# One transformer block with a rebuilt prologue: how the first four tiles, the FP4 weights and the fifth tile's input are ordered

## The edit

The prologue's gate products use the split form of the loop: high and low halves of weight and input, three F32R matmuls per channel block. The weights are split when they are transposed, the high half by ScalarE and the low half by VectorE; the input of every tile is split likewise, into one pair of buffers (h_hi, h_lo). The input is transposed and modulated by channel blocks (four 128x512 activations a tile) where it was by row blocks (sixteen 128x128). The FP4 words are loaded behind the first tile and ahead of the gate weights and the modulation weights, and their groups are spread over the tiles by a new list. Tile 4's transposes, modulation and split move from the end of the prologue into chunks 0 and 1 of FFN tile 0, and its four gate products, with the scans and tails beside them, from chunks 0 and 1 to chunks 2 and 3. The row of the residual's second gain (GB) is made last, and the first gain is clamped after its transpose. The diff is cut to its core; removed lines of the old step list are left out.

```diff
-        dq_banks = [ups] + yps[0:2]
-        xT_banks = yps[2:4]
+        dq_banks = [ups, yps[0]]
+        xT_first, xT_banks = yps[1:4] + bank[0:1], yps[1:4]
+        gw_banks = [gps, bank[1]]
+        pair = [bank[1], bank[0]]
...
+        MODS = [CA, SA, GA, CB, SB, GB]
+        MOD_T = [0, 1, 2, 3, 4]
+        def unpack(gi):
+            return [("unpack", gi)]
+        def dq_of(gi, lo, hi):
+            first = GROUP_END[gi - 1] if gi else 0
+            return [("dq", u_) for u_ in range(first + lo, min(first + hi, GROUP_END[gi]))]
+        def stats(m):
+            return [("stat", m, 0), ("stat", m, 1)]
+        def normed(m):
+            return [("anorm", m, 0), ("anorm", m, 1)]
+        def modulation(t):
+            return [("mod", t), ("modrow", t)]
+        def transposed(m):
+            return [("xT", m, 0), ("xblk", m, 0), ("xT", m, 1), ("xblk", m, 1), ("split", m, 0), ("xT", m, 2),
+                    ("xblk", m, 2), ("split", m, 1), ("xT", m, 3), ("xblk", m, 3), ("split", m, 2), ("split", m, 3)]
+        def gated_block(m, e, fill=()):
+            return [("gate", m, e)] + list(fill) + [("tanh", m, e)]
+        PROLOGUE = stats(0) + normed(0) + [("xT", 0, c_) for c_ in range(DC)] + unpack(0) + dq_of(0, 0, 6)
+        PROLOGUE += [("gw", k) for k in range(DC)] + unpack(1) + modulation(0) + dq_of(1, 0, 4) + [("modT", 0)]
+        PROLOGUE += modulation(1) + dq_of(1, 4, 6) + unpack(2) + [("modT", 1)]
+        PROLOGUE += [x for x in transposed(0) if x[0] != "xT"] + [("gs", 0), ("vec", 0)]
         for m in range(TPB):
+            if m:
+                PROLOGUE += transposed(m) + modulation(m + 1)
+                PROLOGUE += unpack(m + 2) + gated_block(m, 0) + [("modT", m + 1)]
+            else:
+                PROLOGUE += gated_block(m, 0) + dq_of(2, 0, 2)
+            PROLOGUE += gated_block(m, 1) + stats(m + 1) + dq_of(m + 2, *((0, 2) if m else (2, 4)))
+            PROLOGUE += [("scan", 0), ("scan", 1)] if m == TPB - 1 else []
+            PROLOGUE += gated_block(m, 2) + normed(m + 1) + dq_of(m + 2, *((2, 4) if m else (4, 6)))
+            PROLOGUE += ([("scan", 2)] if m == TPB - 1 else []) + gated_block(m, 3)
+            PROLOGUE += dq_of(m + 2, 4, 6) if m else []
+        PROLOGUE += [("scan", 3), ("sum", 0), ("deff", 0)] + [("tail", e) for e in range(DC)] + unpack(TPB + 2)
+        PROLOGUE += [("yT", 0), ("yT", 1), ("rstdp", 0), ("yT", 2), ("yT", 3), ("rstdp", 1)] + modulation(5)
+        PROLOGUE += dq_of(TPB + 2, 0, 4) + [("fix", 5), ("normp", 0), ("normp", 1)]
+        PROLOGUE += [("hT2", c_) for c_ in range(DC)]
...
             sp.dma_start(crow, cond).then_inc(S_["cond_in"], 16)
-            load_x_attn(0, 0)
-            load_x_attn(0, 1)
-            load_mod(0)
-            load_x_attn(0, 2)
-            load_x_attn(0, 3)
-            load_mod(1)
-            sp.dma_start(gwr[:, :, :], gate_w.rearrange("(c p) d -> p c d", p=P)).then_inc(S_["gw_in"], 16)
-
+            for s in range(NSUB):
+                load_x_attn(0, s)
             gsrc = gu_packed.rearrange("(c w j) k -> j w c k", w=WPG, j=8)
             for j in range(8):
                 sp.dma_start(gpk[WPG * j:WPG * (j + 1), :, :], gsrc[j]).then_inc(S_["gpk_in"], 16)
+            sp.dma_start(gsrow[:, :], gu_scales).then_inc(S_["gs_in"], 16)
+            sp.dma_start(gwr[:, :, :], gate_w.rearrange("(c p) d -> p c d", p=P)).then_inc(S_["gw_in"], 16)
             with nc.allow_non_contiguous_dma(reason="small vectors by channel"):
                 for i, v in enumerate((a, b, c, d, gate_b)):
                     sp.dma_start(vec[:, i, :], v.rearrange("(c p) -> p c", p=P)).then_inc(S_["vec_in"], 16)
                 for c_ in range(DC):
                     sp.dma_start(lrv[:, c_, :], d_lr_v[:, P * c_:P * (c_ + 1)].rearrange("r p -> p r")
                                  ).then_inc(S_["lr_in"], 16)
-            load_mod(2)
             sp.dma_start(lru[:, :, :], d_lr_u.rearrange("(c p) r -> p c r", p=P)).then_inc(S_["lr_in"], 16)
-            sp.dma_start(dpk[:, :, :], dn_packed.rearrange("(c p) k -> p c k", p=P)).then_inc(S_["dpk_in"], 16)
-            sp.dma_start(gsrow[:, :], gu_scales).then_inc(S_["gs_in"], 16)
-            for c_ in range(NSUB):
-                load_scales(c_)
+            load_mod(0)
+            load_mod(1)
 
...
-                if kind == "xT" and q < TPB - 1:
-                    load_x_attn(q + 1, item[2])
-                if kind == "mod" and q < NMOD - 1:
-                    load_mod(q + 1)
-                if kind == "modT" and q == 4:
-                    sp.wait_ge(S_["mod_fix"], 2 * FIXES)
-                    sp.dma_start(gb_dram, mrow[:, GB * D:(GB + 1) * D]).then_inc(S_["gb_saved"], 16)
-                if kind == "gate":
+                if kind == "xT" and item[2] == DC - 1 and q < TPB:
+                    for s in range(NSUB):
+                        load_x_attn(q + 1, s)
+                    if q == 0:
+                        load_mod(2)
+                        load_mod(3)
+                        sp.dma_start(dpk[:, :, :], dn_packed.rearrange("(c p) k -> p c k", p=P)
+                                     ).then_inc(S_["dpk_in"], 16)
+                        for c_ in range(NSUB):
+                            load_scales(c_)
+                if kind == "modT" and q in (2, 3):
+                    load_mod(q + 2)
...
-            def x_evac(m, s):
-
-                if m == 0 and s == 0:
-                    batch_cols(modA, (SA, CA), bt_of(m), "modA_ok")
-                act.wait_ge(S_["xT_mm"], 4 * m + s + 1)
-                if s == 0 and m >= 2:
-                    act.wait_ge(S_["ug_done"], 4 * m - 4)
-                src = xT_banks[s % 2]
-                for c_ in range(DC):
-                    ins = nc.scalar.activation(hT_of(m)[:, c_, P * s:P * (s + 1)], src[:, P * c_:P * (c_ + 1)],
-                                               ACT.Identity, bias=modA[:, 0, c_:c_ + 1], scale=modA[:, 1, c_:c_ + 1])
-                ins.then_inc(S_["hT_ok"], 1)
-
             def x_block(m, c_, src):
 
                 if m % TPB == 0 and c_ == 0:
                     batch_cols(modA, (SA, CA), bt_of(m), "modA_ok")
-                if c_ == 0:
-                    act.wait_ge(S_["ug_done"], 4 * m)
+                if c_ == 0 and m >= 2:
+                    act.wait_ge(S_["ug_done"], 4 * (m - 1 if early_tile(m) else m))
                 act.wait_ge(S_["xT_mm"], 4 * m + c_ + 1)
-                nc.scalar.activation(chan_a[:, c_, :], src[:, :], ACT.Identity,
+                nc.scalar.activation(hT_of(m)[:, c_, :], src[:, :], ACT.Identity,
                                      bias=modA[:, 0, c_:c_ + 1], scale=modA[:, 1, c_:c_ + 1]).then_inc(S_["hT_ok"], 1)
 
             def split_h(m, c_):
 
-                if m == TPB:
-                    act.wait_ge(S_["gb_saved"], 16)
                 act.wait_ge(S_["hT_ok"], 4 * m + c_ + 1)
-                act.wait_ge(S_["gate_mm"], 4 * m)
-                nc.scalar.activation(h_hi[:, c_, :], chan_a[:, c_, :], ACT.Copy).then_inc(S_["h1a_ok"], 1)
+                if m:
+                    act.wait_ge(S_["gate_mm"], 4 * m)
+                nc.scalar.activation(h_hi[:, c_, :], hT_of(m)[:, c_, :], ACT.Copy).then_inc(S_["h1a_ok"], 1)
 
...
+            def gate_rows(k):
                 act.wait_ge(S_["gw_mm"], k + 1)
-                nc.scalar.activation(WG[:, k, :], bank[k % 2][:, :], ACT.Copy).then_inc(S_["gw_ok"], 1)
-            act.wait_ge(S_["vec_in"], 80)
...
                         x_block(m + 1, 2 * i - 18, apb)
+                    if n == 0 and i in (0, 1):
+                        x_block(m, 2 * i, apb)
                     if q:
                         chunk_h1(q - 1)
-                    if with_a and i in (0, 1):
-                        gate_tanh(m, 2 * i, apb)
+                    if with_a and i in (g0, g0 + 1):
+                        gate_tanh(m, 2 * (i - g0), apb)
                     if n and i == 1:
                         square(n - 1, 0)
                         square(n - 1, 1)
                         square(n - 1, 2)
-                    if with_a and i in (0, 1):
-                        gate_tanh(m, 2 * i + 1, apb)
+                    if n == 0 and i in (0, 1):
+                        split_h(m, 2 * i)
+                        x_block(m, 2 * i + 1, apb)
+                        split_h(m, 2 * i + 1)
+                    if with_a and i in (g0, g0 + 1):
+                        gate_tanh(m, 2 * (i - g0) + 1, apb)
...
-                dve.wait_ge(S_["h1a_ok"], 4 * (m - TPB) + k + 1)
-                dve.wait_ge(S_["gate_mm"], 4 * m)
-                nc.vector.tensor_tensor(h_lo[:, k, :], chan_a[:, k, :], h_hi[:, k, :].bitcast(F32),
+                dve.wait_ge(S_["h1a_ok"], 4 * m + k + 1)
+                if m:
+                    dve.wait_ge(S_["gate_mm"], 4 * m)
+                nc.vector.tensor_tensor(h_lo[:, k, :], hT_of(m)[:, k, :], h_hi[:, k, :].bitcast(F32),
```

(230 more changed lines are left out.)

118 lines of the change are left out of this document (51 added, 67 removed).

## The computation

```python
mod = (silu(c) @ wmod).reshape(4, 6, 1, 512)
sa, ca, ga, sb, cb, gb = (mod[:, i] for i in range(6))
ga, gb = sign(ga) * maximum(abs(ga), .25), sign(gb) * maximum(abs(gb), .25)
h = layernorm(x) * (1 + ca) + sa
u_g = h * sigmoid(h @ gate_w.T + gate_b)
d_eff = d + mean(u_g, tokens) @ d_lr_u @ d_lr_v / 4
aa = tanh(a)                       # s[t] = aa * s[t-1] + b * u_g[t], first step with max(aa, 1e-6)
x = x + ga * (c * s + d_eff * u_g)
h = layernorm(x) * (1 + cb) + sb
gate, up = split(h @ w_gu.T)       # w_gu: FP4, [2816, 512], scale per 128 inputs
y = (silu(gate) * up) @ w_down.T   # w_down: FP4, [512, 1408]
x = x + gb * y / sqrt(mean(y * y) + 1e-6)
```

## The kernel as it stood

| | us |
|---|---|
| time, median of 3 runs | 1612.46 (1612.12 to 1612.72) |
| time of the profiled execution | 1615.65 |
| its span | 1613.9 |
| PE busy in the span | 1496.3 (93%) |
| DVE busy | 1245.3 (77%) |
| ACT busy | 859.7 (53%) |
| POOL busy | 748.7 (46%) |

### Its profile

One profiled execution on the slowest core, in us unless ns is written; L12 is line 12 of the kernel. 1 busy time (PEld: TensorE's weight loads), 2 busy tenths in 40 slices (PEclk: granted clock), 3 DMA queues, 4 the chain that ended last, 5 costly groups with the idle time before them and its releaser, 6 DMA issues.

```text
span 1613.9 us, 21991 instructions
## 1 busy us (share of the span) xinstructions
PE 1496.3 (93%) x6674; PEld 1160.2 (72%) x6674; DVE 1245.3 (77%) x1998; ACT 859.7 (53%) x1452; POOL 748.7 (46%) x795
## 2 busy tenths in 40 slices
PE   6776489999999999999999999999999999999997
PEld 2333368888887888788877888887877777777785
DVE  2336577888878797988888797979888796978764
ACT  3452636555564746566554747565554545454543
POOL 3102235454644454554545454645545454546354
PEclk9988599999999999999999999999999999999999
DMA  7414111232313040322323140412222122112110
GB/s 197 137 59 138 62 60 46 78 105 72 112 59 118 21 136 35 107 83 72 111 66 118 38 139 18 144 37 97 87 72 86 53 73 66 66 55 70 46 53 27
DMA packets 79263, 129.87 MB, mean 80 GB/s; under 512 B 15772, under 2 KB 17692, under 8 KB 79144
## 3 DMA queue, kind: packets, MB, share of 16 engines
q1 hardware_dynamic: 79144, 128.45, 24.7%
HBM read 78.08 MB, written 50.34 MB: 80 GB/s over the span
## 4 chain that ended last, share of the span: by engine, by line
PE 69%; DVE 8%; issue 7%; POOL 2%; ACT 1%; POOLq 0%; DVEq 0%; ACTq 0%
PE y_ps L1311 8%; PE y_ps L1313 8%; PE y_ps L1312 8%; PE bank L1298 6%; PE gate_ps L1298 6%; PE up_ps L1298 6%; PE bank L1299 5%; PE gate_ps L1299 5%; PE up_ps L1299 5%; PE bank L1246 5%; PE bank L1251 2%; DVE gate_sum L1009 2%; DVE up_sum L1009 2%; PE bank L1269 2%; PE bank L1277 2%
## 5 line engine op out<-in xcount | busy, mean ns | idle before, releaser
L540 POOL TENSOR_TENSOR up_sum<-up_sum,gate_sum 128x512 f32<-128x512 f32 x176 | 288.6, 1640 | 336.8 <-ACT gate_sum L712 332.6
L547 POOL TENSOR_TENSOR h<-up_sum,h 128x512 fp32r<-128x512 f32 x176 | 229.3, 1303 | 144.0 <-ACT h L718 144.0
L1311 PE MATMUL y_ps<-dn_w,h 128*128 128x512 f32 x704 | 277.0, 393 | 3.1 <-POOL h L547 1.2
L1313 PE MATMUL y_ps<-dn_w,h 128*128 128x512 f32 x704 | 276.1, 392 | 0.0
L1312 PE MATMUL y_ps<-dn_w,h 128*128 128x512 f32 x704 | 275.7, 392 | 0.0
L712 ACT ACTIVATE gate_sum<-gate_sum 128x512 f32<-128x512 f32 x176 | 111.3, 633 | 296.2 <-DVE gate_sum L1009 294.9
L1298 PE MATMUL up_ps<-ffn_x,gu_w 128*128 128x512 f32 x469 | 192.4, 410 | 5.7 <-DVE gate_sum L1009 5.1
L1298 PE MATMUL gate_ps<-ffn_x,gu_w 128*128 128x512 f32 x470 | 192.4, 409 | 5.5 <-DVE gate_sum L1009 4.4
L1298 PE MATMUL bank<-ffn_x,gu_w 128*128 128x512 f32 x469 | 192.1, 410 | 4.8 <-DVE gate_sum L1009 4.1
L718 ACT ACTIVATE h<-up_sum 128x512 fp32r<-128x512 f32 x176 | 111.5, 633 | 159.1 <-POOL up_sum L540 158.8
L1009 DVE SCALAR_TENSOR_TENSOR gate_sum<-bank,gu_scale,gate_sum 128x512 f32<-128x512 f32 x176 | 131.4, 747 | 76.3 <-PE bank L1299 76.2
(11 more groups left out here) (135 smaller groups left out, 2755.3 us busy)
## 6 DMA issues: line engine op xcount, KB each, us to landing
rows<-in_L_attn_u_dram SPq DMA_DIRECT2D x64, 256.0 KB, 4.0
ug_scratch<-ugo SPq DMA_DIRECT2D x64, 256.0 KB, 2.4
chan_p<-ug_scratch SPq DMA_DIRECT2D x64, 256.0 KB, 3.0
xb<-in_L_attn_u_dram SPq DMA_DIRECT2D x64, 256.0 KB, 3.8
xnew_scratch<-xb SPq DMA_DIRECT2D x64, 256.0 KB, 2.0
xb<-xnew_scratch SPq DMA_DIRECT2D x32, 256.0 KB, 4.9
fin<-xnew_scratch SPq DMA_DIRECT2D x32, 256.0 KB, 5.2
out_dram<-xb SPq DMA_DIRECT2D x32, 256.0 KB, 2.0
```

What stands on the lines that cost most here:

```text
L540: nc.gpsimd.tensor_tensor(Tu[:, q % 2, :], Tu[:, q % 2, :], Tg[:, q % 2, :], ALU.mult).then_inc(S_["h_ok"], 1)
L547: nc.gpsimd.tensor_tensor(H2[:, q % 2, :], Tu[:, q % 2, :], H1[:, q % 2, :].bitcast(F32), ALU.subtract).then_inc(S_["h2_ok"], 1)
L1311: nc.tensor.matmul(yps[s][:, :], H1[:, q % 2, rows_], V1[:, i, :], start=(i == 0), stop=False)
L1313: nc.tensor.matmul(yps[s][:, :], H2[:, q % 2, rows_], V1[:, i, :], start=False, stop=(i == NCH - 1)).then_inc(S_["d_mm"], 1)
```

## Measured

New time over old: 0.9846, so faster.

| | before | after |
|---|---|---|
| time, median (us) | 1612.59 (4 runs) | 1589.86 (4 runs, 1587.53 to 1592.03) |
| ratio to before | | 0.9846, 95% interval 0.9826 to 0.9866 |
| span of the profiled execution | 1613.9 | 1588.2 |

What follows compares the result with a forecast made beforehand. The prediction took waits between engines in the prologue as the bound, with TensorE near full in the FFN loop. It summed 1612.5 - 33.5 (earlier FFN start) - 6.2 (split-weight wait) + 4 (tile 4's work) to about 1577 us, range 1565 to 1594.

Steps and rivals of the forecast that it cites:

- The main cause: Prologue, first to last gate product: waits between engines, not a full engine, make it 122 us for about 64 us busy.
- an estimate of 22 us a tile: Prologue, first four tiles: 22 us each from a first gate at about 42 us, so the last gate ends near 130.
- The split products: Prologue gate products: a split one costs 2.75 us where an FP32 one takes 5.3 us in the mean.
- The first gate product: Start of the prologue: modulation weights land later, so the first gate starts at about 42 us instead of 31.78.
- Moving tile 4's input into FFN tile 0: End of prologue: tile 4's transposes leave the path, 8.6 us; its transposes and splits return inside FFN tile 0, about 4 us.
- The 6.24 us that TensorE waited for split weights: Inside FFN tile 0: this TensorE wait goes, as the weights are split early.
- The tail: Last gate product to FFN: 33 us, so the FFN starts near 164 us.
- The strongest way to be slower: Prologue: single h_hi/h_lo pair makes tiles wait; with late loads 36 us a tile, about 1632 us; chance of slower 0.05.

## Looking back

### Why the prediction was right in direction and range, and 12.9 us too low

The prediction was 1577 us with a range of 1565 to 1594; 1589.86 us was measured, against 1612.59 before.

**The main cause was named, but not its largest part.** The gain comes from the stretch in which TensorE makes the gate products of the first four tiles, 122.05 us before and 84.17 after; the later start of that stretch took 19.26 us of it back. The prediction said that waits between engines bound it and estimated 88 us, an estimate of 22 us a tile that it did not add up from the steps, so that its closeness is in part luck. It named the unpacking only as standing before VectorE's scans. What makes it short is above all that VectorE unpacks each group of FP4 words ahead of the tile's gate products, so that TensorE doesn't stand still for them: with each of four unpackings put directly before its own transposes, the kernel took 1608.89 us, TensorE waited 19.8 us for words, and the stretch was 104.3 us. The time is 19.0 us above that of the kernel after by the medians; by the ratios to the kernel before (0.9962 against 0.9846) three quarters of the gain are given back. It isn't a pure undoing, as the kernel before waited 11.0 us for words in this stretch, with 4.4 + 3.7 us around the modulation products and 5.3 us for tile 1's rows; what became of those last was not tested one by one. And 10.4 us of TensorE's work left the stretch only to stand ahead of it or behind it.

**The split products counted for less than their arithmetic.** The prediction set 2.75 us against 5.3 for a gate product. The 5.3 us is eight times the mean duration of one matmul, 0.667 us, but matmuls overlap: the 64 matmuls of that group were busy 33.2 us, 4.15 us a product. All sixteen products were busy 63.6 us before and 54.1 after, 9.5 us less where the prediction's two figures make it 41. Both hold time at a low clock (0.89 granted over that stretch before, 0.94 after). With FP32 products put back in the prologue alone the kernel took 1597.7 us: 7.8 us more, of which 2.9 us is a later first product that comes from how the edit waits.

**The first gate product was the step that failed:** forecast at 42 us, it started at 51.04, 9 us late. The prediction put this stage down to modulation weights that land late. In the trace of the kernel after, TensorE first waits 14.1 us for the first unpacked words, and its first modulation product then waits last for VectorE, not for a load. What made the words late is a collision of two engines. In these lines of the kernel after, one of the eight shift instructions of the first unpacking on VectorE takes 12.08 us, where their median is 0.33, and it ends 0.2 us behind GpSimd's copy of the scales:

```profile
12.94 12.08 DVE L1072 TENSOR_SCALAR nib<-gu_words 128x352 int32<-128x352 int32 x1
```

```profile
12.90 11.92 POOL L558 COPY gu_scale_perm<-gu_scale_rows 4x2816 f16<-4x2816 f16 x1 [3.39 <-DMA gu_scale_rows<-_ffn_gate_up_scales_dram]
```

Before, the copy ran from 31.78 to 43.84 us, beside no unpacking; loading the words and scales first brought the two together. With the copy on ScalarE the shifts took 2.11 us. With the copy on GpSimd but behind the first unpacking they took 2.11 us as well, and the first gate started at 44.88 us with a time of 1584.29 us. So the collision explains at least 6.2 of the 9 us. The full 11.75 us of the longer unpacking came back in no run: in this one the copy drew out the second unpacking by 3.8 us instead, and the second modulation product took 1.6 us more at a lower granted clock (0.69 against 1.00). The Trainium skill, SBUF — State Buffer, section "Who interferes with whom", says that VectorE in a 2-port mode, which a tensor_scalar can enter, and GpSimd shut each other out for a whole instruction, the first to issue winning. The trace agrees in form: one instruction of 12.08 us, and normal ones before and behind it. That this shift ran in a 2-port mode no run shows.

**Moving tile 4's input into FFN tile 0 was mis-sized in both terms.** The prediction took 8.6 us off the path and gave 4 back. With that input put back at the end of the prologue, the way from last gate to FFN grew by 4.0 us only and FFN tile 0 shrank by 7.9 us. The 6.24 us that TensorE waited for split weights before did go, but FFN tile 0 is as long as it was (96.40 against 96.24 us) where the prediction had it 2.2 us shorter. TensorE is busy 2.4 us longer in it, and it waits 6.3 us there for VectorE where it waited 2.3: before the longest of these waits ends, at 187.66 us, VectorE works at a scan and only then at the sum that TensorE needs.

**The tail was 37.1 us, not 33.** ScalarE's normalization of tile 0 starts at 164.45 us, though GpSimd has its last factor at 159.58. The last modulation row (160.02 us), which the change moved here, and three copies of FFN weights stand ahead of it in ScalarE's order:

```profile
160.02 0.59 ACT L725 ACTIVATE gb_rows<-gate_ps 4x512 f32<-4x512 f32 x1 [11.53 <-PE gate_ps L1339]
161.18 1.23 ACT L738 ACTIVATE dn_w<-raw 128x512 fp32r<-128x512 f32 x2 [0.57 <-DVE raw L1086]
163.91 0.63 ACT L738 ACTIVATE dn_w<-raw 128x512 fp32r<-128x512 f32 x1 [1.50 <-DVE raw L1086]
164.45 2.28 ACT L630 ACTIVATE y_out<-xb,rsP 128x512 f32<-128x512 f32 x2
```

This is read from the trace and was not tried. Against the 163 us that the prediction's stages add up to, the FFN's start at 172.35 us is +9.0 (first gate), -3.8 (stretch) and +4.1 (tail); FFN tile 0 adds 2.4. **The strongest way to be slower,** one pair of split inputs for all tiles, did not come: TensorE waited 2.0 us in all for h_hi in the stretch.

### What to carry to other kernels

In a start-up where every engine walks one list of steps, put a slow step of one engine ahead of long work of the engine that needs its result; here the place of four unpackings of 3 to 4 us was worth about 19 us. When loads are put in another order, look at which instructions will then run side by side, not only at when each can start. Work moved out of a start-up into a full loop is paid for again there, so price it on the engine that the loop waits for.

### What the runs showed that was not expected

A permuting copy of only 4 partitions x 2816 half-precision elements takes 11.92 us on GpSimd and 12.13 us on ScalarE, about 4.2 and 4.3 ns for each element of a partition, where ScalarE copies 128x512 FP32 elements in about 0.6 us. Moving it to another idle engine therefore moved its cost. A single VectorE instruction was drawn out from 0.33 to 12.08 us by it.
